# Sixteen gated experts: spreading fourteen rows of combine weights by DMA instead of by TensorE

## The chip, the cores and the metric

The kernel runs on the 8 cores of one Trainium2 chip. Cores 0 to 3 lie on one die, 4 to 7 on the other. Each batch element (there are two) is worked on by four cores. Until the last block all four compute the same 1,024 tokens, so the cores hardly differ before that. The metric is the time on the device of the slowest core, in microseconds. The median of three runs before the change is 415.89 us (413.7 to 415.91).

## The reference, cut to what matters

The reference is a tower of token blocks on 64 features: patch embedding, graph attention, gated experts, attention, experts, a linear-attention encoder, experts, attention, experts. The change touches the first layer of experts only:

```
def _L0_ffn(x, gate_w, gate_b, w1, w2, w3):        # x: layer norm of h, 1024 tokens x 64
    logits = x @ gate_w + gate_b                   # 16 experts
    top2 values and indices, softmax over the two  # the weights of the two chosen experts
    c[token, e] = weight of expert e, 0 if it isn't chosen
    for e in range(16):
        out += c[:, e] * ((silu(x @ w1[e]) * (x @ w2[e])) @ w3[e])   # 64 -> 128 -> 64
h = h + out
```

All 16 experts are computed for all tokens, and `c` has two entries per token that aren't zero. As `x @ w2[e]` is linear, the kernel multiplies the tokens by `c` before that product instead of the result after it.

## The kernel before, in words

**Layout.** The 1,024 tokens lie feature by partition in `xt`, 128 partitions by 512 columns: the even tiles of 128 tokens are on partitions 0 to 63 (64 features), the odd ones on partitions 64 to 127. A product with 64 rows of weights is therefore made as two, one in the upper and one in the lower half of TensorE's rows, which run side by side. Each fp32 matmul stands in the trace as two records.

**The router** (`Router`, run inside `norm_stage`) makes logits, takes the two best and forms the combine weights with the token on the partition. VectorE (`choose`) goes through numbered steps, each for two halves of the tokens; a semaphore `rt_step` counts them. The last steps are: `both`, the sum of the two choices' rows (L1218); `high`, a copy of it rounded to fp32r (L1223); `low`, the remainder of that rounding (L1228). `turn` waits for step number `LAST` and transposes the pairs (L1079) into PSUM. VectorE copies one half of the result to `tw.ct` (L1232), ScalarE the other (L1108), at the end of `exponentials`, behind its silus of the first four experts (`beside_turn`). So `ct` holds, on 128 partitions by 512 tokens, the high and the low part of each expert's row of weights for even and odd tiles. GpSimd (`clear`) builds the selectors (L1116), 128 by 2,048.

**The experts** (`swiglu_experts_stage`). The stage is a block: all engines meet before it and after it. For each expert e there are, on TensorE in this order, which is written out by hand:

1. `spread_over_rows(e + 2)` (L1510): one fp32r product of a selector and `ct`, which puts expert e + 2's row of weights on all partitions, in PSUM bank 7. It waits until VectorE has read the bank's last content.
2. `ups.products(e + 4)` (L1281, from `xt`): the first product of expert e + 4, four records.
3. `ups.weighted_products(e + 1)` (L1281, from `x_xs`): the second one of expert e + 1, from the weighted tokens.
4. the product with `w3` of expert e (L1526), into bank 6, accumulated over all experts.

ScalarE makes silu of the first product (L1307). VectorE makes `x_hid(e)` (L1561, silu times second product) and then the weighted tokens `x_xs(e + 2)` = `xt` times the spread weights (L1551). At the end the sum is copied (L1468), transposed (L1534) and added to `h` (L1573), and the next layer norm begins within the same block (L413 to L436 on VectorE, and L429 on GpSimd).

**Loads in the same stage.** SP issues five DMAs at its start: `mid` and `late`, weights of later layers, each in two halves of 64 partitions (L1494), and `bias_strips`, 4 MB for the next attention (L1495). GpSimd waits for the first four to have landed (L1500) before the first root of the next layer norm (L429). The strips are awaited at the next attention's first use of them (L734).

Of the kernel before, what the change touches and what calls it, by code (L numbers as in the profile page):

```python
# [961 lines left out]
class Router:  # L962
# [5 lines left out]
    def __init__(self, tw, experts, gate, bias, second_softmax, selectors, ups, next_func, hidden=None, own=False,  # L968
                 paired=False, warm=()):
        self.paired, self.warm = paired, warm  # L970
        self.tw, self.E, self.gate, self.bias, self.second = tw, experts, gate, bias, second_softmax
        self.selectors, self.ups, self.next_func, self.hidden = selectors, ups, next_func, hidden
        self.own, self.halves, self.tpg = own, 1 if own else G, NTO if own else TPG
        self.nt, self.w = self.halves * self.tpg, self.tpg * P // (2 if paired else 1)
        self.made, self.step, self.ex, self.turned, self.cleared = (
            tw.counter(x) for x in ("rt_made", "rt_step", "rt_exp", "rt_turned", "rt_cleared"))
        self.hidden_made, self.hidden_kept = tw.counter("rt_hidden_made"), tw.counter("rt_hidden_kept")


        self.GAP = 3  # L980
        self.TURN = 5
        self.SHARE = 8
        self.LAST = 14 if second_softmax else 11

    def after(self, step, b):

# [123 lines left out]
    def clear(self, pool):  # L1110


        pool.memset(self.lg[:, :, :], -3.0e38).then_inc(self.cleared.sem, 1)
        if self.paired:
            pool.memset(self.cp[:, :, :, :, :], 0.0).then_inc(self.cleared.sem, 1)
            pool.tensor_scalar(self.selectors[:, :, :], wide(self.tw.w("pair_rows"), D), 1.0, 1.0, ALU.mult, ALU.mult)  # L1116
        else:
            pool.memset(self.cp[:, :, :, :], 0.0).then_inc(self.cleared.sem, 1)
            pool.tensor_scalar(self.selectors[:, :, :], wide(self.tw.w("expert_rows")[:, 0:self.E], self.selectors.shape[2]),
                               1.0, 1.0, ALU.mult, ALU.mult)  # L1120

    def choose(self, dve):
# [92 lines left out]
        for b in range(self.halves):  # L1215

            wait_step(b, hits + 2)
            done(b, nc.vector.tensor_tensor(both[:, half(b)], c2[:, half(b), 0], c2[:, half(b), 1], ALU.add))  # L1218
        for b in range(self.halves):

            wait_step(b, hits + 3)
            high, whole = self.parts(b, 0)
            done(b, nc.vector.tensor_copy(high.bitcast(F32R), whole))  # L1223
        for b in range(self.halves):

            wait_step(b, hits + 4)
            (low, whole), high = self.parts(b, 1), self.parts(b, 0)[0]
            done(b, nc.vector.tensor_tensor(low, whole, high, ALU.subtract))  # L1228
# [5 lines left out]
    def passed(self):  # L1234
        self.made.passed(self.halves)
        self.step.passed(self.halves * self.LAST)
        self.ex.passed(self.halves * (2 if self.second else 1))
        self.cleared.passed(2)
        self.turned.passed(self.halves)
        if self.hidden:  # L1240
            self.hidden_made.passed(G)
            self.hidden_kept.passed(G)


class SwigluUps:
# [225 lines left out]
def swiglu_experts_stage(tw, h, ups, later, strips, following):  # L1471
# [9 lines left out]
    y_copied, y_ready, y_added = (tw.counter(x) for x in ("x_ycopied", "x_yready", "x_yadded"))  # L1481
    Y, SPREAD = 6, 7
    FINAL = (7, 0)
    with ExitStack() as ctx:
        hid = tw.sb("x0_hid", [P, 2, 2 * BANK], ctx=ctx)
        yt = tw.sb("x0_yt", [P, BANK], ctx=ctx)
        block = ctx.enter_context(nc.Block())

        @block.sync
        def _(sp):  # L1490

            for raw, src in later:
                for half in range(2):
                    sp.dma_start(raw[64 * half:64 * half + 64, :], src).then_inc(tw.later_landed, 16)  # L1494
            sp.dma_start(strips[0][:, :, :], strips[1]).then_inc(tw.strips_landed, 16)  # L1495
# [7 lines left out]
        @block.tensor  # L1503
        def _(pe):
            def spread_over_rows(e):


                if e >= 1:
                    pe.wait_ge(scaled.sem, scaled(e))
                nc.tensor.matmul(ps[:, SPREAD, :], tw.sel128[:, 2 * e:2 * e + 2, :].rearrange("p r d -> p (r d)"), tw.ct[:, :],  # L1510
                                 start=True, stop=True).then_inc(spread.sem, 1)

            spread_over_rows(0)
            ups.products(pe, ups.ahead)
            spread_over_rows(1)
            ups.weighted_products(pe, 0)
            for e in range(E0):
                if e + 2 < E0:
                    spread_over_rows(e + 2)
                if ups.ahead < e + ups.ahead < E0:  # L1520
                    ups.products(pe, e + ups.ahead)
                if e + 1 < E0:
                    ups.weighted_products(pe, e + 1)
                pe.wait_ge(hid_ready.sem, hid_ready(e + 1))
                for r in range(2):
                    mm = nc.tensor.matmul(ps[D * r:D * r + D, Y, :], tw.w("l0_w3")[:, e * D:(e + 1) * D],  # L1526
                                          hid[:, e % 2, r * BANK:(r + 1) * BANK], start=(e == 0), stop=(e == E0 - 1))
                mm.then_inc(down.sem, 1)
            for b in range(G):

                pe.wait_ge(y_copied.sem, y_copied(b + 1))
                for k in range(TPG // 2):
                    c = (TPG // 2 * b + k) * P
                    mm = nc.tensor.transpose(ps[:, FINAL[b], k * P:(k + 1) * P], yt[:, c:c + P], tw.w("ident"))  # L1534
                mm.then_inc(y_ready.sem, 1)
# [8 lines left out]
        def _(dve):  # L1544
            def weight_tokens(e):


                dve.wait_ge(spread.sem, spread(e + 1))
                if e >= 2:
                    dve.wait_ge(up2.sem, up2(e - 1))  # L1550
                nc.vector.tensor_tensor(xs[:, e % 2, :], tw.xt[:, :], ps[:, SPREAD, :], ALU.mult).then_inc(scaled.sem, 1)  # L1551

            weight_tokens(0)
            weight_tokens(1)
# [11 lines left out]
            for b in range(G):  # L1566
                if b == G - 1:
# [1 line left out]
                    dve.wait_ge(y_added.sem, y_added(1))  # L1569
                    following.begin(dve, h)  # L1570
                dve.wait_ge(y_ready.sem, y_ready(b + 1))
                rows = h[:, TPG * b:TPG * b + TPG, :]
                nc.vector.tensor_tensor(rows, rows, ps[:, FINAL[b], 0:TPG * D].rearrange("p (k d) -> p k d", d=D),  # L1573
                                        ALU.add).then_inc(y_added.sem, 1)
    for s in (up, up2, spread, silu, scaled, hid_ready, down):
        s.passed(E0)
    for s in (y_copied, y_ready, y_added):
        s.passed(G)

# [840 lines left out]
def vit_tower_kernel(nc, x, wk, early, mid, late, full, row, toeplitz, qk, out):  # L2420

    with ExitStack() as ctx:
# [42 lines left out]
        with ExitStack() as l0:  # L2465
            tw.early = tw.sb("early", [P, tw.early_lay.n], ctx=l0)
            with ExitStack() as at:
# [6 lines left out]
                                lambda m, t: tw.xn[:, t, :], lambda g: tw.w("ident"), None, "add",  # L2474
                                lambda g, j: h[:, QT * (2 * g + j):QT * (2 * g + j + 1), :],
                                beside=lambda pool: await_weights(tw, pool), following=norm_r0, warm=6)
            tw.ct = tw.sb("ct0", [P, BANK], F32R, ctx=l0)
            tw.sel128 = tw.sb("sel128", [P, E0 * 2, D], F32R, ctx=l0)
            ups = SwigluUps(tw, l0)
            norm_stage(tw, h, router=Router(tw, E0, early_part("l0_gate"), tw.r("l0_gate_b"), False,  # L2480
                                            tw.sel128, ups, ACT.Silu, paired=True), norm=norm_r0)
# [262 lines left out]
```

## Time and profile before

| | |
|---|---|
| median of 3 runs | 415.89 us (413.7 to 415.91) |
| profiled execution: its own time | 412.57 us |
| its span on the slowest core (core 3) | 410.8 us |
| spans of the 8 cores | 404.0 to 410.8 us |
| mean granted TensorE clock, core 3 | 0.930 |
| PE busy | 348.7 us (85%) |
| DVE busy | 210.7 us (51%) |
| ACT busy | 166.8 us (41%) |
| POOL busy | 52.8 us (13%) |
| DMA | 14.84 MB |
| stage of the first experts | about 72.4 to 127 us of the span |

The span runs from the first to the last instruction of the slowest core; the time of the execution is some 1.8 us longer. PE is TensorE's matmuls, PEld its weight loads, DVE VectorE, ACT ScalarE, POOL GpSimd, SP SyncE. Busy times of TensorE are modelled, since matmuls overlap: a matmul's record is longer than the distance to the next one.

### The profile page before, as it was taken

To read this page: it belongs to the slowest core of one execution; us is meant where nothing else is said; L and a number is where in the kernel's file an instruction comes from. 1 tells how busy PE (TensorE), PEld (TensorE's weight loads), DVE (VectorE), ACT (ScalarE), POOL (GpSimd) and SP (SyncE) were. 2 spreads that over 40 slices of the span, in tenths; PEclk is the share of its full clock that TensorE was granted. 3 is DMA by queue.
4 is the path that set the end of the run, shared out by engine and by line. 5 is a ranking of instruction groups with operands and counts; after the bars stand their busy time and mean duration, and the time that the engine had idled before them with its cause. 6 is when DMAs were issued, how large, how long until landed. Compare 5 with 4: busy or idle time off the path is not lost. (4 is left out here: it accounts for less than half of the span.)

```text
span 410.8 us, 5509 instructions; the slowest of 8 cores (404.0 to 410.8 us)
## 1 busy us (share of the span) xinstructions
PE 348.7 (85%) x2019; PEld 199.2 (49%) x2019; DVE 210.7 (51%) x604; ACT 166.8 (41%) x307; POOL 52.8 (13%) x75
## 2 busy tenths in 40 slices
PE   4868998999996899587888998989878779999966
PEld 3543564333324455443665756666533635556533
DVE  1046736655564662665646536464343359666241
ACT  1024725222201694150566365555442057555121
POOL 0010023000002201401421211302200200000210
PEclk9898999999998999799899599999989599999985
DMA  8990000893000000100000000000000000000000
GB/s 167 221 297 37 0 2 2 177 353 104 0 1 0 2 0 2 52 2 0 0 2 0 2 1 2 0 2 0 2 0 0 2 0 1 2 0 2 2 0 6
DMA packets 4326, 14.84 MB, mean 36 GB/s; under 512 B 846, under 2 KB 3278, under 8 KB 3788
## 3 DMA queue, kind: packets, MB, share of 16 engines
q1 hardware_dynamic: 4300, 14.50, 13.7%
q8 instruction: 16, 0.26, 0.3%
q14 instruction: 10, 0.08, 0.1%
HBM read 14.43 MB, written 0.07 MB: 35 GB/s over the span
## 5 line engine op out<-in xcount | busy, mean ns | idle before, releaser
L234 PE MATMUL ps<-idle 128*128 128x512 f32 x141 | 49.2, 481 | 15.2 <-PEq L613 5.3
L429 POOL TENSOR_TENSOR ln_rstd<-ln_widened,minus_half 128x4 f32<-128x4 f32 (+1 forms) x31 | 31.9, 1036 | 209.3 <-DVE ln_widened L422 209.3
L234 PEld LDWEIGHTS ps<-idle 128*128 128x128 f32 x141 | 29.2, 222 | 24.1 <-issue 17.7
L744 DVE TENSOR_REDUCE a_raw_max<-ps 128x1 f32<-128x1024 f32 x24 | 29.4, 1224 | 20.0 <-PE ps L643 19.6
L655 PEld LDWEIGHTS ps<-w_full,a_prob 128*128 128x128 f32 x256 | 28.0, 142 | 23.6 <-ACT a_prob L710 12.5
L655 PE MATMUL ps<-w_full,a_prob 128*128 128x128 f32 x256 | 35.3, 282 | 1.0 <-ACT a_prob L710 0.3
L643 PE MATMUL ps<-xt,a_q 64*128 64x512 f32 x96 | 27.5, 657 | 5.1 <-ACT a_prob L710 3.8
L710 ACT ACTIVATE a_prob<-ps,a_nmax 128x1024 f32<-128x1024 f32 x24 | 26.9, 1121 | 7.4 <-DVE a_nmax L747 7.2
L699 ACT COPY a_prob_t<-ps 128x512 f32<-128x512 f32 x32 | 19.0, 592 | 25.6 <-PE ps L655 25.6
L1307 ACT ACTIVATE x_silus<-ps 128x1024 f32<-128x1024 f32 x16 | 16.2, 1023 | 30.0 <-PE ps L1281 30.0
L1561 DVE TENSOR_TENSOR x_hid<-x_silus,ps 128x1024 f32<-128x1024 f32 x16 | 19.5, 1221 | 16.4 <-PE ps L1281 16.4
L671 PE MATMUL ps<-a_prob_t,a_v 128*64 128x256 f32 x192 | 24.9, 389 | 0.2 <-ACT a_prob_t L699 0.2
L756 DVE COPY a_prob_t<-ps 128x512 f32<-128x512 f32 x24 | 16.4, 684 | 4.3 <-PE ps L655 4.3
L1281 PE MATMUL ps<-xt,early 64*128 64x512 f32 x64 | 17.6, 636 | 0.5 <-ACT x_silus L1307 0.5
L1526 PE MATMUL ps<-x_hid,w_full 128*64 128x512 f32 x64 | 17.3, 618 | 0.4 <-DVE x_hid L1561 0.4
L1281 PE MATMUL ps<-x_xs,early 64*128 64x512 f32 x64 | 16.9, 605 | 0.0
L802 POOL TENSOR_TENSOR h<-h,a_y 128x128 f32<-128x128 f32 x12 | 5.5, 456 | 84.4 <-DVE a_y L786 83.9
L671 PEld LDWEIGHTS ps<-a_prob_t,a_v 128*64 128x64 f32 x192 | 12.3, 136 | 7.6 <-issue 2.7
L643 PEld LDWEIGHTS ps<-xt,a_q 64*128 64x128 f32 x96 | 7.8, 190 | 13.9 <-issue 8.4
L1691 DVE TENSOR_TENSOR xp_hid<-xp_a,ps 128x1024 f32<-128x1024 f32 x7 | 8.5, 1221 | 11.1 <-PE ps L1612 11.0
L1551 DVE TENSOR_TENSOR x_xs<-xt,ps 128x512 f32<-128x512 f32 x16 | 11.0, 688 | 4.0 <-PE ps L1510 4.0
L734 DVE CUSTOM_DVE_ANT_0 a_logits<-ps,bias_strips 128x1024 f32<-128x1024 f32 x8 | 9.8, 1224 | 5.8 <-PE ps L643 5.7
(239 smaller groups left out, 577.5 us busy)
## 6 DMA issues: line engine op xcount, KB each, us to landing
bias_strips<-in_toeplitz SPq DMA_DIRECT2D x1, 4096.0 KB, 22.9
w_full<-in_full SPq DMA_DIRECT2D x1, 2172.5 KB, 21.7
early<-in_early SPq DMA_DIRECT2D x2, 1028.0 KB, 15.0
mid<-in_mid SPq DMA_DIRECT2D x2, 834.0 KB, 8.7
series<-in_x SPq DMA_DIRECT2D x2, 576.0 KB, 8.0
series<-in_x SPq DMA_DIRECT2D x2, 448.0 KB, 11.3
late<-in_late SPq DMA_DIRECT2D x2, 289.0 KB, 11.7
qk_rows<-in_qk SPq DMA_DIRECT2D x1, 512.0 KB, 4.2
```

The costliest lines, as they stand in the source:

```text
L234: self.nc.tensor.matmul(self.ps[:, bank, :], self.idle[:, 0:P], self.idle[:, :], start=True, stop=True)
L429: pool.tensor_tensor(self.rstd[:, t], self.widened[:, t], self.tw.minus_half[:, t], ALU.pow)\
L643: mm = nc.tensor.matmul(ps[:, S_BANK + 2 * (i % 2) + r, :], query(g, j, nt)[row], keys[row, :], start=True, stop=True)
L655: mm = nc.tensor.transpose(ps[:, T_BANK + half, k * P:(k + 1) * P], prob[:, u % 2, (4 * half + k) * P:(4 * half + k + 1) * P], tw.w("ident"))
L671: mm = nc.tensor.matmul(ps[64 * j:64 * j + 64, O_BANK + g % 2, 0:Q], value(members[j], 2 * (w % 4) + w // 4), prob_t[:, g % 2, j, w, :], s ...
L699: nc.scalar.copy(prob_t[:, g % 2, j, 4:8, nt * P:(nt + 1) * P], ps[:, T_BANK + 1, :].rearrange("p (a b) -> p a b", a=4)).then_inc(pt_secon ...
L710: nc.scalar.activation(prob[:, i % 2, :], source, ACT.Exp, bias=nmax[:, i:i + 1], scale=scale, accum_out=total[:, g, nt, j:j + 1]).then_in ...
L744: nc.vector.tensor_reduce(raw_max[:, i:i + 1], source, AX.X, ALU.max, negate=True)\
L756: nc.vector.tensor_copy(prob_t[:, g % 2, j, 0:4, nt * P:(nt + 1) * P], ps[:, T_BANK, :].rearrange("p (a b) -> p a b", a=4)).then_inc(pt_fi ...
L1281: mm = nc.tensor.matmul(tw.ps[:, bank + r, :], tw.early[row, first:first + H0], tokens[row, :], start=True, stop=True)
L1526: mm = nc.tensor.matmul(ps[D * r:D * r + D, Y, :], tw.w("l0_w3")[:, e * D:(e + 1) * D], hid[:, e % 2, r * BANK:(r + 1) * BANK], start=(e = ...
L1561: nc.vector.tensor_tensor(hid[:, e % 2, :], silus[:, e % ups.buffers, :], tw_banks(tw, ups.second_bank(e)), ALU.mult)\
```

## The change

- `tw.ct` and the selectors become plain fp32. `both` is written straight to where the transposes read it; the steps `high` and `low` are gone for this router (`LAST` is 9 instead of 11). Only four selector rows are built instead of 32.
- Experts 0 and 1 still get their weights by a product with a selector, now in fp32.
- For experts 2 to 15, SP issues at the start of the stage two DMAs each, 28 in all, ahead of the loads of `mid`, `late` and the strips. Each reads one row of `ct` (one partition, 512 words, 2 KB) and writes it to 64 partitions of a new tile `x0_rows`. Every expert has a semaphore of its own, which VectorE awaits before it makes the weighted tokens, now from SBUF and not from PSUM.

```diff
-        self.LAST = 14 if second_softmax else 11
+        self.LAST = 14 if second_softmax else 9 if paired else 11
...
+            pool.tensor_scalar(self.selectors[:, :, :], wide(self.tw.w("pair_rows")[:, 0:self.selectors.shape[1]], D),
+                               1.0, 1.0, ALU.mult, ALU.mult)
...
+            if self.paired:
+                done(b, nc.vector.tensor_tensor(self.parts(b, 0)[0], self.by_pair(c2[:, half(b), 0]),
+                                                self.by_pair(c2[:, half(b), 1]), ALU.add))
+            else:
+                done(b, nc.vector.tensor_tensor(both[:, half(b)], c2[:, half(b), 0], c2[:, half(b), 1], ALU.add))
+        for b in range(0 if self.paired else self.halves):
...
+BY_PRODUCT = 2
...
+    spread_landed = {e: nc.alloc_semaphore(f"x0_landed{e}") for e in range(BY_PRODUCT, E0)}
...
+        rows = tw.sb("x0_rows", [P, E0 - BY_PRODUCT, BANK], ctx=ctx)
...
         @block.sync
         def _(sp):
+            for e in range(BY_PRODUCT, E0):
+                for r in range(2):
+                    sp.dma_start(rows[D * r:D * r + D, e - BY_PRODUCT, :],
+                                 tw.ct[D * r + e:D * r + e + 1, :].unsqueeze(1).to_broadcast([1, D, BANK]))\
+                        .then_inc(spread_landed[e], 16)
             for raw, src in later:
...
-                if e + 2 < E0:
+                if e + 2 < BY_PRODUCT:
                     spread_over_rows(e + 2)
...
-                dve.wait_ge(spread.sem, spread(e + 1))
                 if e >= 2:
                     dve.wait_ge(up2.sem, up2(e - 1))
-                nc.vector.tensor_tensor(xs[:, e % 2, :], tw.xt[:, :], ps[:, SPREAD, :], ALU.mult).then_inc(scaled.sem, 1)
+                if e < BY_PRODUCT:
+                    dve.wait_ge(spread.sem, spread(e + 1))
+                    weights = ps[:, SPREAD, :]
+                else:
+                    dve.wait_ge(spread_landed[e], 32)
+                    weights = rows[:, e - BY_PRODUCT, :]
+                nc.vector.tensor_tensor(xs[:, e % 2, :], tw.xt[:, :], weights, ALU.mult).then_inc(scaled.sem, 1)
...
-            tw.ct = tw.sb("ct0", [P, BANK], F32R, ctx=l0)
-            tw.sel128 = tw.sb("sel128", [P, E0 * 2, D], F32R, ctx=l0)
+            tw.ct = tw.sb("ct0", [P, BANK], ctx=l0)
+            tw.sel128 = tw.sb("sel128", [P, BY_PRODUCT * 2, D], ctx=l0)
```

## Rows read from the trace of the kernel before

**Rows 1.** Windows over two periods: PE, PEld, DVE, ACT, POOL busy us (xcount), PEclk, DMA share, GB/s

```profile
81.29:84.65 3.36, 3.36 (x16) 1.07 (x14) 1.91 (x3) 1.02 (x1) 0.00 (x0) 1.00 1.31 290
114.89:117.39 2.50, 2.50 (x12) 0.69 (x10) 1.91 (x3) 0.00 (x0) 0.00 (x0) 1.00 0.00 0
```

**Rows 2.** Timeline of one period: start us, us, engine, line, out<-in, [idle before <-releaser]

```profile
80.45 1.22 DVE L1561 TENSOR_TENSOR x_hid<-x_silus,ps 128x1024 f32<-128x1024 f32 x1 [1.29 <-PE ps L1281]
81.29 0.50 PE L1510 MATMUL ps<-ct,sel 128*128 128x512 f32 x1
81.72 1.13 PE L1281 MATMUL ps<-xt,early 64*128 64x512 f32 x4
81.83 0.69 DVE L1551 TENSOR_TENSOR x_xs<-xt,ps 128x512 f32<-128x512 f32 x1 [0.15 <-PE ps L1510]
82.68 1.02 PE L1281 MATMUL ps<-x_xs,early 64*128 64x512 f32 x4
82.90 1.02 ACT L1307 ACTIVATE x_silus<-ps 128x1024 f32<-128x1024 f32 x1 [2.33 <-PE ps L1281]
83.64 1.08 PE L1526 MATMUL ps<-x_hid,w_full 128*64 128x512 f32 x4
```

**Rows 3.** Timeline of the router's end, to the copies of `ct`

```profile
69.97 0.35 DVE L1218 TENSOR_TENSOR rt_both<-rt_combine 128x64 f32<-128x64 f32 x2
69.98 1.94 ACT L1307 ACTIVATE x_silus<-ps 128x1024 f32<-128x1024 f32 x2 [0.32 <-PE ps L1281]
...
70.78 0.66 PE L1079 MATMUL ps<-w_full,rt_pair 128*128 128x128 f32 x4
...
71.82 0.37 ACT L1108 CAST ct<-ps 128x256 fp32r<-128x256 f32 x1
```

**Rows 4.** Timeline of the stage's start

```profile
72.44 1.10 SPq L1494 DMA_DIRECT2D mid<-in_mid  x2
...
72.48 0.47 PE L1510 MATMUL ps<-ct,sel 128*128 128x512 f32 x1 [1.04 <-PEq L500]
...
74.82 0.57 SPq L1495 DMA_DIRECT2D bias_strips<-in_toeplitz  x1
...
76.75 0.68 DVE L1551 TENSOR_TENSOR x_xs<-xt,ps 128x512 f32<-128x512 f32 x1
```

**Rows 5.** Windows over loads: 64-partition halves (first), 128 partitions (others)

```profile
74.00:82.00 8.00, 8.00 (x32) 2.65 (x32) 5.63 (x7) 2.05 (x2) 0.00 (x0) 1.00 0.93 200
86.00:92.00 6.00, 6.00 (x26) 1.85 (x24) 3.22 (x4) 2.05 (x2) 0.00 (x0) 1.00 1.07 437
26.00:30.00 4.00, 3.02 (x16) 2.01 (x16) 1.42 (x4) 0.81 (x3) 0.00 (x0) 1.00 0.98 408
```

**Rows 6.** DMA issues: out<-in, KB each, median us from issue to landing

```profile
bias_strips<-in_toeplitz SPq DMA_DIRECT2D x1, 4096.0 KB, 22.9
...
late<-in_late SPq DMA_DIRECT2D x2, 289.0 KB, 11.7
...
out_h<-h SPq DMA_DIRECT2D x1, 64.0 KB, 1.6
```

**Rows 7.** The same of two early loads, with their issues in the timeline

```profile
11.03 0.57 SPq L281 DMA_DIRECT2D w_full<-in_full  x1
11.65 0.43 SPq L282 DMA_DIRECT2D w_row<-in_row  x1
...
w_full<-in_full SPq DMA_DIRECT2D x1, 2172.5 KB, 21.7
...
w_row<-in_row SPq DMA_DIRECT2D x1, 333.5 KB, 21.9
```

**Rows 8.** Timeline from the last period to the next attention's first scores

```profile
122.40 1.08 PE L1526 MATMUL ps<-x_hid,w_full 128*64 128x512 f32 x4 [0.37 <-DVE x_hid L1561]
...
125.73 1.05 POOL L429 TENSOR_TENSOR ln_rstd<-ln_widened,minus_half 128x4 f32<-128x4 f32 x1 [58.81 <-DVE ln_widened L422]
...
138.20 1.23 DVE L734 CUSTOM_DVE_ANT_0 a_logits<-ps,bias_strips 128x1024 f32<-128x1024 f32 x1 [1.49 <-PE ps L643]
```

**Rows 9.** Timeline: one VectorE addition from SBUF alone, one with PSUM

```profile
125.48 0.42 DVE L436 TENSOR_TENSOR ln_xc<-h,ln_moments 128x256 f32<-128x256 f32 x1
125.82 0.42 DVE L1573 TENSOR_TENSOR h<-h,ps 128x256 f32<-128x256 f32 x1
```

## What was predicted, before the changed kernel ran

> **What bounds the kernel now.** I read the busy shares first (PE 85%), then windows over the stage that the change touches. In a steady period PE has work in all 3.36 us of 3.36, VectorE in 1.91, ScalarE in 1.02 [rows 1]. The timeline shows what a period is made of: L1510 at 81.29, the first product at 81.72, the second at 82.68, `w3` at 83.64, the next L1510 at 84.65 (81.29 + 3.36). So the spreading slot is 0.43 us, the others 0.96, 0.96 and 1.01; they sum to 3.36 and nothing is waited for. VectorE's `x_hid` is ready at 81.67, some 2 us before its product starts; the silu has 2.33 us of idle time before it [rows 2]. The stage is bound by TensorE's order of work. Without L1510 a period is 2.93 us, still above VectorE's 1.91 and the loop of first product, silu, next first product (81.72 to 82.90, plus 1.02, plus a hand-over: about 2.4 us). In the last periods, without a first product, it falls from 2.50 to 2.07, VectorE's 1.91 being close below.
>
> **The change part by part.**
>
> *Removed: 14 slots of 0.43 us* = 6.0 us on the path. The 14 include two in the short periods, where 0.43 still fits above VectorE.
>
> *Removed: two router steps.* They lie between `both` (ends 70.32) and the transposes (70.78), 0.5 us. But the router ends with ScalarE's copy at 71.82, and that starts when the silus from 69.98 on are through, not when the transposes are (the first half of them is done by 71.1) [rows 3]. What is late next is ScalarE, so I count 0; if that cover were gone it would be at most -0.5. The smaller selector build on GpSimd (it ends at 67, long before) is 0 too.
>
> *Changed: two spreads in fp32.* An fp32 product is two records where L1510 is one, each about 0.43 [rows 2]. Both are at the head of the stage, the first with VectorE waiting for it: 2 x 0.43 = +0.9.
>
> *Changed: the multiply reads SBUF, not PSUM.* An addition of 256 columns takes 0.42 us either way [rows 9]: 0.
>
> *Added: 28 DMAs.* SP issues one in 0.55 to 0.57 us (two took 1.10) [rows 4], so 28 take 16 us, 1.1 per expert, below 2.93: issuing isn't the bound. The first pair for `x0_rows` could land at 72.44 + 0.57 + 1.6 (issue to landing of the small store of `h` [rows 6]) = 74.6 or a little later. It is needed at 76.75 [rows 4], about 0.9 later in the new kernel. So everything hangs on one unknown: how fast a transfer goes whose source is one partition.
>
> Each moves 64 x 2 KB = 131 KB. Rows of such a source don't exist, so bounds:
> - *Low end*: the source doesn't limit, only the 64 partitions written do. Loads in halves of 64 partitions went at 200 GB/s [rows 5]: 0.66 us each, 18 us in all, 1.3 us per expert, hidden. There is a row for it: `w_row`, one row of DRAM given to 128 partitions (333.5 KB), landed 0.8 us behind the 2,172 KB issued just before it (11.65 + 21.9 against 11.03 + 21.7 = 33.5 against 32.7) [rows 7]. But its source isn't SBUF.
> - *High end*: the rate goes with the partitions reached, 200 / 64 = 3.1 GB/s: 42 us each.
> - *Between*: loads to 128 partitions went at 408 and 437 GB/s, to 64 at 200 [rows 5]. The same 16 DMA engines were busy (share 0.93 to 1.07), so it is not the engines that halved the rate but the way into half of the partitions. I read that as parallel lanes into SBUF, as many as engines, eight for each half: 200 / 8 = 25 GB/s per lane. One partition lies on one lane, all 16 engines ask for it there: 131 / 25 = 5.24 us per DMA.
>
> I take 5.24: it is the nearest to rows that concern SBUF, while the low end's row is for DRAM. An expert's two source rows lie in different halves, so on two lanes; an engine has only 8 KB of each transfer to move and can have the next one under way. So an expert gets its rows every p = 5.24 us (side by side), against p = 10.5 (in turn).
>
> The Trainium skill (SBUF — State Buffer, section "Door 1: The DMA port swizzle") says that DMA reaches SBUF through 16 ports of eight partitions each, and that a transfer confined to one of them measured 27.6 GB/s. The first half of this the trace bears out (200 against 437 GB/s), for a single partition no row exists. By 27.6 GB/s p would be 4.75 and the result 443 instead of 449. It is a rule against this change.
>
> *What a slow p costs.* After the last pair landed the tail is serial: multiply 0.69, second product 1.13, `x_hid` 1.22, `w3` 1.08 and about 0.4 of hand-overs = 4.5; from there to the next layer norm's root on GpSimd 125.73 - 123.48 = 2.25 [rows 2, 8]. That gives a root at 72.44 + 1.6 + 14p + 4.5 + 2.25 = 80.8 + 14p. But the root also waits for `mid` and `late`, which now queue behind the 28: before they landed by 73.58 + 12.3 = 85.9 (issue at 73.58, 11.7 the median [rows 6], the later half 0.6 more), now at 85.9 + 14p. The later of the two holds: **root at 85.9 + 14p instead of 125.73, so the shift is 14p - 39.8.** For p = 5.24: 73.4 - 39.8 = **+33.6 us**, of which 28.5 are the experts and 5.1 GpSimd's wait, with VectorE's normalizing and all engines at the block's end behind it. The strips (landed 74.82 + 22.9 = 97.7, now 171.1) are needed at 138.20 + 33.6 = 171.8 [rows 4, 6, 8]: just in time, +0. The 6.0 saved and 0.9 added on TensorE don't show, since it waits. It would then idle 2.3 us of each 5.24. Should its clock fall to 1.2 GHz there, 2.93 us of work become at most 5.9, i.e. +0.6 per expert, 8.7 in all, of which 5.1 is covered by the landing: at most +3.6.
>
> **Sum.** On the profiled execution's own time: 412.57 + 33.6 = 446.2. That execution (span 410.8) is 3.3 us, 0.8%, below the median; on the median 415.89 + 33.6 = 449.5. I say 449.
>
> **The rivals.**
>
> *Source not limiting: faster.* Speaks for it: `w_row` [rows 7]. Against: rows 5. The price is 0.9 - 6.0 = -5.1: **410.8** (407 to 413). It decides for p below 2.84, where 14p - 39.8 crosses zero.
>
> *In turn, not side by side.* The halves of `mid` and `late`, issued within 2 us, together went at 200 GB/s and not at 400 [rows 5]: two transfers to different halves did not add up. There each engine had far more than 8 KB per transfer, which is why I put it second. p = 10.5: 147 - 39.8 = +107, **523**; with partial overlap anything from 449 up.
>
> The Trainium skill (SBUF — State Buffer, section "Can I just issue two DMAs to hit both halves?") states that two such transfers gained 6% together. By its two figures p is 2 x 4.75 / 1.06 = 9.0, the result 502.
>
> *Between.* A lane gives more than I think to one row, or three lanes are busy at once: p about 3, shift 0 to +5: **416 to 420**.
>
> *Worse than a lane.* One partition gives less than the lane's 25 GB/s: half of it and side by side gives the 523 above, in turn 670.
>
> **How the numbers follow.** One lane, side by side or nearly (437 to 475): 0.42. In turn or mostly (475 to 525): 0.18. Worse: 0.07. Between, within 0.5% (2 us, about what a measurement of this kernel can tell from no change): 0.04; just above it: 0.03. Source not limiting: 0.26. Faster 0.26, same 0.04, slower 0.70. The range has to reach the faster case, 408, and most of "in turn", 515; what is left out is "worse", the top of "in turn" and a little below 408. The likeliest case's own range is 437 to 475.
>
> **What would show it.** In the changed kernel's profile:
> - L1551 of experts 2 to 15 waits for the DMA (idle before it, released by the `x0_rows` issues); its starts lie p apart. Near 2.9 apart with no such wait: faster case. 5 apart: mine. 10: in turn.
> - DMA GB/s in the stage: 2 x 131 KB / p = 50 (mine), 25 (in turn), about 200 for the first 18 us (faster).
> - The root L429 behind the landing of `late`, not right behind its L422; L734 with no wait for the strips, or a short one.
> - The router's end: L1108 still starts at about 71.8, the first L1510 at 72.5, now with two records.
> - Wrong if an early pair lands within 2 us of its issue while L1551 still waits for later ones: then it would be something other than the source's rate, such as SP's issuing.

## The result, and the profile after

The changed kernel takes **445.83 us** (median of 10 runs, 441.43 to 463.01) against 415.9 for the kernel before in the same rounds: a ratio of **1.0703, with the interval 1.0641 to 1.0765**, 29.9 us more. The ratio is taken over the executions in which neither die fell into the slower state that some executions of any kernel show; the two medians are over all ten. The forecast was 449 us, slower. The profiled execution took 442.52 us (before: 412.57, so +29.95), its slowest core 440.8 (core 4). All rows of the kernel after are of core 4.

VectorE's instructions in the stage, from the timeline (start us, us, engine, line, out<-in, [idle before <-releaser]). L1573 is the weighting of the tokens, L1551 before:

```profile
73.60 0.69 DVE L1573 TENSOR_TENSOR x_xs<-xt,ps 128x512 f32<-128x512 f32 x1 [1.93 <-PE ps L1526]
75.72 0.69 DVE L1573 TENSOR_TENSOR x_xs<-xt,ps 128x512 f32<-128x512 f32 x1 [1.43 <-PE ps L1526]
83.28 0.69 DVE L1573 TENSOR_TENSOR x_xs<-xt,x_rows 128x512 f32<-128x512 f32 x1 [5.21 <-DMA x_rows<-ct]
86.64 0.69 DVE L1573 TENSOR_TENSOR x_xs<-xt,x_rows 128x512 f32<-128x512 f32 x1 [1.53 <-DMA x_rows<-ct]
...
133.85 0.69 DVE L1573 TENSOR_TENSOR x_xs<-xt,x_rows 128x512 f32<-128x512 f32 x1 [3.00 <-DMA x_rows<-ct]
138.62 0.69 DVE L1573 TENSOR_TENSOR x_xs<-xt,x_rows 128x512 f32<-128x512 f32 x1 [2.95 <-DMA x_rows<-ct]
142.83 0.69 DVE L1573 TENSOR_TENSOR x_xs<-xt,x_rows 128x512 f32<-128x512 f32 x1 [2.38 <-DMA x_rows<-ct]
149.39 0.17 DVE L422 TENSOR_SCALAR ln_widened<-ln_moments 128x4 f32<-128x4 f32 x1
```

Every one of the fourteen waits for its rows (the page's line below has all of them). From 83.28 to 142.83 there are 13 distances: p = 59.55 / 13 = **4.58 us** an expert, where the period was 3.36 [rows 1]. Over the eight cores p is 4.55 to 4.66. The first pair is late: 10.9 us after its issue.

SP's queue, same view:

```profile
72.42 63.82 SPq L1505 DMA_DIRECT2D x_rows<-ct  x28
136.29 4.89 SPq L1510 DMA_DIRECT2D mid<-in_mid  x2
141.22 1.29 SPq L1510 DMA_DIRECT2D late<-in_late  x2
142.56 0.84 SPq L1511 DMA_DIRECT2D bias_strips<-in_toeplitz  x1
```

The 28 issues take 63.82 us, 2.28 each, where the issues of before took 0.55 [rows 4]. Now the windows before and after the first landing (columns as in [rows 1]), and two lines of the profile's page, the wait of all fourteen and the issues with their median to landing:

```profile
72.42:83.28 10.86, 7.27 (x24) 2.00 (x24) 2.60 (x3) 2.05 (x2) 0.00 (x0) 0.98 0.81 42
83.28:142.83 59.55, 45.55 (x144) 11.21 (x144) 23.71 (x27) 10.23 (x10) 0.00 (x0) 0.84 0.88 63
```

```profile
L1573 DVE TENSOR_TENSOR x_xs<-xt,x_rows 128x512 f32<-128x512 f32 x14 | 9.7, 693 | 41.0 <-DMA x_rows<-ct 41.0
x_rows<-ct SPq DMA_DIRECT2D x28, 128.0 KB, 9.0
```

The sixteen DMA engines are busy for 0.88 of the time and move 63 GB/s, where the same share gave 200 to 437 [rows 5]. So I read them as held up in their transfers, not short of work. TensorE has idle stretches, and the granted clock of the window is 0.84: part of the products run at the lower of its two levels.

Start and end of the stage, from the timeline; they answer to [rows 3, 4] and [rows 8]:

```profile
71.80 0.37 ACT L1108 COPY ct<-ps 128x256 f32<-128x256 f32 x1
...
72.47 1.10 PE L1526 MATMUL ps<-ct,sel 128*128 128x512 f32 x2 [1.04 <-PEq L500]
73.49 1.13 PE L1289 MATMUL ps<-xt,early 64*128 64x512 f32 x4
...
146.38 1.08 PE L1542 MATMUL ps<-x_hid,w_full 128*64 128x512 f32 x4 [0.38 <-DVE x_hid L1583]
...
154.42 1.02 POOL L429 TENSOR_TENSOR ln_rstd<-ln_widened,minus_half 128x4 f32<-128x4 f32 x1 [89.02 <-DMA late<-in_late]
...
167.56 1.23 DVE L734 CUSTOM_DVE_ANT_0 a_logits<-ps,bias_strips 128x1024 f32<-128x1024 f32 x1 [1.49 <-PE ps L643]
```

The root on GpSimd is released by the landing of `late` at 154.42. VectorE's L422 had ended at 149.56: 4.9 us of wait. L734 starts 29.4 us later than before and waits for a product, not for the strips. On the eight cores the stretch from the stage's first spread to the root is 80.2 to 82.3 us (53.2 before), and from the root to the end of the span 278.5 to 286.4 (278.4 to 285.1 before). The whole loss lies in this one stage. In what follows, "start to root" is that first stretch.

### The profile page after: what moved, and what is told of

Same layout as the page of the kernel before. It is cut to its first block and busy times, and to the rows that moved or that the text cites. A ratio compares the mean times of both kernels' runs of the same rounds, so it can differ in the third digit from the quotient of the medians.

```text
span 440.8 us, 5509 instructions; the slowest of 8 cores (433.3 to 440.8 us)
## 1 busy us (share of the span) xinstructions
PE 355.8 (81%) x2007; PEld 198.7 (45%) x2007; DVE 209.3 (47%) x600; ACT 166.4 (38%) x307; POOL 51.3 (12%) x75
## 5 line engine op out<-in xcount | busy, mean ns | idle before, releaser
L744 DVE TENSOR_REDUCE a_raw_max<-ps 128x1 f32<-128x1024 f32 x24 | 29.4, 1224 | 18.4 <-PE ps L643 18.0
L1289 PE MATMUL ps<-x_xs,early 64*128 64x512 f32 x64 | 21.2, 748 | 17.2 <-DVE x_xs L1573 17.2
L643 PE MATMUL ps<-xt,a_q 64*128 64x512 f32 x96 | 26.6, 636 | 5.1 <-ACT a_prob L710 3.8
L1573 DVE TENSOR_TENSOR x_xs<-xt,x_rows 128x512 f32<-128x512 f32 x14 | 9.7, 693 | 41.0 <-DMA x_rows<-ct 41.0
L1542 PE MATMUL ps<-x_hid,w_full 128*64 128x512 f32 x64 | 20.8, 735 | 0.9 <-DVE x_hid L1583 0.9
L1289 PEld LDWEIGHTS ps<-x_xs,early 64*128 64x128 f32 x64 | 6.0, 220 | 31.5 <-DVE x_xs L1573 29.3
L1289 PE MATMUL ps<-xt,early 64*128 64x512 f32 x64 | 18.6, 670 | 0.5 <-ACT x_silus L1315 0.5
## 6 DMA issues: line engine op xcount, KB each, us to landing
bias_strips<-in_toeplitz SPq DMA_DIRECT2D x1, 4096.0 KB, 22.3
```

The costliest lines, as they stand in the source:

```text
L643: mm = nc.tensor.matmul(ps[:, S_BANK + 2 * (i % 2) + r, :], query(g, j, nt)[row], keys[row, :], start=True, stop=True)
L744: nc.vector.tensor_reduce(raw_max[:, i:i + 1], source, AX.X, ALU.max, negate=True)\
L1289: mm = nc.tensor.matmul(tw.ps[:, bank + r, :], tw.early[row, first:first + H0], tokens[row, :], start=True, stop=True)
```

## The experiments

### Which property of the transfers sets their pace

The rates to be explained: 2 x 131 KB in 4.58 us is 57 GB/s, 28.6 from each of two source partitions.

**e2: another source, nothing else changed.**

```diff
-                                 tw.ct[D * r + e:D * r + e + 1, :].unsqueeze(1).to_broadcast([1, D, BANK]))\
+                                 tw.ct[D * r:D * r + D, :])\
```

> The changed kernel, but each of the 28 transfers reads 64 different partitions of ct (partition p to partition p) instead of one partition 64 times; bytes and number of transfers are unchanged, the weights that reach the experts are not the reference's. Theory A: 200 GB/s, 0.66 us each, time about 411 us. Rival B (SP needs 2.3 us per transfer): 445 us. Rival C (SBUF to SBUF is slow as such, 57 GB/s): 445 us.

Measured, in one run: 408.91 us. Window in the stage, and the page's line of the issues:

```profile
76.00:90.00 14.00, 13.46 (x56) 4.15 (x56) 9.71 (x11) 3.67 (x5) 0.00 (x0) 1.00 0.89 204
```

```profile
x_rows<-ct SPq DMA_DIRECT2D x28, 128.0 KB, 2.3
```

Same count, same bytes, same destinations, same queue: 204 GB/s instead of 63, landing after 2.3 us instead of 9.0, SP issues all 28 in 17.82 us, and no L1573 waits. So the slow pace, and with it SP's slow issuing, comes from 64 partitions being filled out of one.

**e3: both transfers of an expert from the same partition.**

```diff
-                                 tw.ct[D * r + e:D * r + e + 1, :].unsqueeze(1).to_broadcast([1, D, BANK]))\
+                                 tw.ct[e:e + 1, :].unsqueeze(1).to_broadcast([1, D, BANK]))\
```

> The changed kernel, but both transfers of an expert read the same partition e of the lower half (the odd tiles get the even tiles' weights, so the result isn't the reference's). Theory A: one source instead of two, 27 to 28 GB/s in all, 9.4 to 9.8 us per expert instead of 4.6 to 4.9; by 14p - 39.8 the shift is 92 to 97 us instead of 30, time 507 to 513 us. Rivals B and C: 445 us as before.

Measured, in one run: 499.65 us. Window from the first to the last landing, and the page's line:

```profile
84.01:199.62 115.61, 62.96 (x144) 13.93 (x144) 23.67 (x26) 10.23 (x10) 0.00 (x0) 0.68 0.89 33
```

```profile
x_rows<-ct SPq DMA_DIRECT2D x28, 128.0 KB, 17.4
```

115.61 / 13 = 8.9 us an expert, almost twice 4.58: 262 KB in that time is 29.5 GB/s from one partition. So in the change two rows in different halves really were read side by side, and one source partition gives 28 to 30 GB/s however it is paired. The theory with a limit common to all transfers (445 us) falls. The time is below the 507 to 513 expected, because 8.9 us is below the 9.4 to 9.8 taken for an expert.

**e1: neighbouring experts' rows further apart**, on partitions 4e and 64 + 4e instead of e and 64 + e.

```diff
-                                 tw.ct[D * r + e:D * r + e + 1, :].unsqueeze(1).to_broadcast([1, D, BANK]))\
+                                 tw.ct[D * r + 4 * e:D * r + 4 * e + 1, :].unsqueeze(1).to_broadcast([1, D, BANK]))\
```

(with the router's write to `rt_pair` and the selector rows laid out to match)

> The changed kernel, but the router puts expert e's row of weights on partition 4e of each half instead of partition e, so that the rows of neighbouring experts lie four partitions apart. Same 28 transfers, same bytes, same order, same waits. Theory A (the way out of the one source partition limits, and partitions some way apart have ways of their own): the four or five transfers in flight no longer share one way; the 28 take 14 to 30 us instead of 69, none is waited for after the first pair, the time is that of TensorE's order, about 411 us. Rival B (SP or its queue needs 2.3 us for each such transfer, wherever its source lies) and rival C (a transfer from SBUF to SBUF is slow as such): no difference, 445 us.

Measured: 436.34 us, ratio 1.055 (1.0501 to 1.0598). Window from the first to the last landing on core 0:

```profile
82.08:136.97 54.89, 41.33 (x144) 9.93 (x144) 23.69 (x27) 10.23 (x10) 0.00 (x0) 0.95 0.88 68
```

p = 54.89 / 13 = 4.22 (3.85 to 4.22 over the cores). Neither 411 nor 445: spreading the rows alone gains 8% of the pace. Either the lanes aren't what limits, or through this one queue too few transfers are under way to use several lanes. The next three runs make a table of two by two with this one.

**e8 and e12: rows apart as in e1, and the odd experts' transfers issued by GpSimd** (the same kernel on two chips). Against e1:

```diff
-            for e in range(BY_PRODUCT, E0):
+            for e in range(BY_PRODUCT, E0, 2):
...
+            for e in range(BY_PRODUCT + 1, E0, 2):
+                for r in range(2):
+                    pool.dma_start(rows[D * r:D * r + D, e - BY_PRODUCT, :],
+                                   tw.ct[D * r + 4 * e:D * r + 4 * e + 1, :].unsqueeze(1).to_broadcast([1, D, BANK]))\
+                        .then_inc(spread_landed[e], 16)
```

> The kernel of e1 (rows four partitions apart), with the transfers of the odd experts issued by GpSimd instead of SP, so that each DMA engine has two queues to serve, whose transfers read four different source rows at a time. Theory A1 (in e1 the 16 engines go through the one queue in step, so that only the pair in flight counts and the rows of later experts are asked for too late): with two queues in step up to four source rows are read at once, 110 GB/s instead of 63 to 69, 2.1 to 2.4 us per expert: time 411 to 420. Rival A2 (the limit is per half of the partitions or in the reading side as such, not per source partition): as e1, about 436.

> The kernel of e8 (rows four partitions apart, odd experts by GpSimd's queue), timed, on the chip of e11. By its one look the stage took 55.5 to 57.5 us to the root against 53.2 before, and yet the time was 431.6. Theory A (the longer rest was that look's lower clock on some cores): the ratio is 1.00 to 1.02, about 416 to 423 us, and the time after the root is as before, 278 to 285. Theory B (the stretches of idle TensorE at the stage's start lower the granted clock for what follows in every run): the ratio is 1.03 to 1.05, and root to end is 290 or more on the slowest core.

**e11: the same two queues, rows next to each other as in the change.**

> The changed kernel with one edit: the transfers of the odd experts are issued by GpSimd, those of the even ones by SP; the sources stay as in the change, on neighbouring partitions 2..15 and 66..79. With rows four partitions apart and the same two queues the pace was at most 2.8 us an expert; with one queue and the same neighbouring rows 4.58. Theory A (the source's partitions that lie together share one path, whichever queue asks): the pace stays 4.2 to 4.6 us, start of the stage to the root about 75, and the time about 443 to 446 us. Theory B (it is one queue's order that lets only one expert's pair be read at a time, wherever the rows lie): the pace falls to 2.3 to 2.8, start to root 55 to 58 as with rows apart, the time under 432 us.

Windows of e11 on core 0:

```profile
73.00:80.00 7.00, 6.46 (x24) 1.71 (x22) 2.60 (x3) 1.02 (x1) 7.00 (x14) 1.00 0.86 28
80.00:90.00 10.00, 0.26 (x2) 0.00 (x0) 0.00 (x0) 1.02 (x1) 0.33 (x1) 0.64 0.94 73
90.00:105.00 15.00, 8.62 (x24) 2.33 (x24) 3.65 (x4) 2.05 (x2) 0.00 (x0) 0.73 0.79 77
```

and of e12 on core 0:

```profile
73.00:80.00 7.00, 6.46 (x24) 1.71 (x22) 2.60 (x3) 1.02 (x1) 6.82 (x13) 1.00 0.81 68
80.00:90.00 10.00, 3.45 (x12) 0.80 (x8) 3.17 (x4) 1.02 (x1) 0.59 (x2) 0.65 0.91 200
90.00:105.00 15.00, 15.00 (x58) 4.74 (x56) 8.46 (x10) 4.09 (x5) 0.00 (x0) 0.89 0.86 68
```

The last number is GB/s. One queue: 63 with rows together, 68 apart. Two queues: 73 to 77 together, **200** apart. So both are needed: rows on different lanes, and GpSimd's queue beside SP's. GpSimd issues its fourteen in 7.4 us without being held back, SP its fourteen in 31.4 (e12, until 104.1) and 51.0 (e11). Which queue brings the gain stands in the DMA view of e12, core 0, from 80 to 90 us (queue, packets, MB, share of the 16 engines' time; `q0` is GpSimd's and is there only in runs in which GpSimd issues transfers):

```profile
q0 software_dynamic: 545, 1.48, 70.3%
q1 hardware_dynamic: 319, 0.52, 21.1%
```

GpSimd's queue moves 148 GB/s and SP's 52, no more than it moves alone; in e11 the same view has 0.54 and 0.20 MB. So the gain isn't shared out over two queues: GpSimd's alone moves what five lanes of 28.6 give, and SP's does so in no run with one source row per transfer. GpSimd has all its transfers issued by then and SP only some four under way, which may be the reason; no run separates that from other differences of the two queues. From 90 to 105 in e12, when GpSimd's transfers are nearly through, the rate is again the 68 of e1, 0.93 of the 1.02 MB in SP's queue. All 28 through GpSimd's queue was not run; at 148 GB/s, the rate of this window, an expert's 262 KB would take 1.8 us by estimate, less than TensorE's 2.9.

The Trainium skill ("DMA: Bandwidth & Descriptors", section "Issuing engines are not separate DMA queues") says that starting DMAs from several engines saves only the time of the issuing. The trace doesn't agree for this pattern: 200 GB/s against 68 with the same rows. The port table of the Trainium skill (SBUF — State Buffer, section "Door 1: The DMA port swizzle"), by which partitions 4e of neighbouring experts lie on different ports and partitions e mostly don't, fits the difference of 77 and 200.

The times: e11 440.5 us, ratio 1.0636 (1.0547 to 1.0724), start to root 73.9 to 77.1. The start to root is theory A's and the time 3 us below it, but there is no even pace: on core 0 expert 2 could start at 90.44 and expert 4 only at 110.83, after which TensorE set the pace. e8 gave 431.63 us where 411 to 420 was expected (two runs), e12 a median of 425.15 against 416.83 before on its chip (no interval; by the medians 1.020). The pace in both is TensorE's (2.9 us); start to root is 55.5 to 57.5 in e8, 55.8 to 58.6 in e12, 2 to 5 above 53.2. The first pair is waited for 5.7 to 8.0 us in e12 (core 0: until 86.33), and a second wait soon after costs up to 4.4 more. But from the root to the end e8 has 279.6 to 299.8 us and e12 280.5 to 293.3, where before has 278.4 to 285.1. On e8's core 0 it stands right behind the stage (window from the root to L734):

```profile
129.95:148.46 18.51, 13.52 (x51) 8.27 (x53) 5.51 (x16) 3.73 (x6) 4.22 (x5) 0.55 0.08 32
```

18.5 us at a granted clock of 0.55, where before took 12.5 [rows 8]. On e12's core 1 the low clock (0.76) lies in the last 89 us instead. So e12's ratio lies at the edge of theory A, while the 293.3 us after the root on its slowest core are theory B's. Runs without an idle stretch at the stage's start have such values on some cores too (292.7 in e7, 293.1 in e9), so the idle stretch is not shown to be the cause; what lowers the clock after the stage is left open.

### What the removed and the added work on TensorE is worth

**e4: no transfers at all.**

```diff
-                    dve.wait_ge(spread_landed[e], 32)
-                    weights = rows[:, e - BY_PRODUCT, :]
+                    weights = tw.xt[:, :]
```

(and the 28 issues taken out)

> The changed kernel without the 28 transfers and without the waits for them: experts 2 to 15 multiply the tokens by the tokens themselves (a tile of SBUF of the same size as the weights' rows), which leaves the spreading of fourteen rows out of the computation. This is what TensorE's side of the change is worth when nothing is waited for: 14 slots of 0.43 us less, two fp32 products of 0.43 more each: 5.1 us below the kernel before, about 410.8 us, ratio 0.988. If the saved slots are lost elsewhere (a wait for VectorE or ScalarE takes their place), it is about 415.

Measured: 410.62 us, ratio 0.9916 (0.988 to 0.9951). Timeline:

```profile
73.37 1.10 PE L1521 MATMUL ps<-ct,sel 128*128 128x512 f32 x2 [1.04 <-PEq L500]
74.40 1.13 PE L1289 MATMUL ps<-xt,early 64*128 64x512 f32 x4
75.45 1.13 PE L1521 MATMUL ps<-ct,sel 128*128 128x512 f32 x2
76.51 1.99 PE L1289 MATMUL ps<-x_xs,early 64*128 64x512 f32 x8
...
82.97 1.13 PE L1289 MATMUL ps<-xt,early 64*128 64x512 f32 x4
...
85.89 1.13 PE L1289 MATMUL ps<-xt,early 64*128 64x512 f32 x4
```

The period is 85.89 - 82.97 = 2.92, as worked out. Start to root is 48.84 on cores 0 to 3 (49.7 on the others), so the slots are worth 53.24 - 48.84 = 4.4, against 5.1 in the forecast's sum. From the head of the stage the rest comes out: an fp32 spread takes 74.40 - 73.37 = 1.03 and 76.51 - 75.45 = 1.06, i.e. 1.05 for the two records and not 0.86. So it costs 2 x 0.62 = 1.24 more than two fp32r ones. With 4.4 left, 5.6 must have gone: 13 slots of 0.43, not 14; I take the missing one to be at the head, where TensorE waits for VectorE anyway.

**e7: all sixteen spreads as fp32 products, no transfers** (`BY_PRODUCT = 16`).

> The changed kernel with all 16 experts' weights spread by fp32 products on TensorE and no transfer (BY_PRODUCT 16): the change's other half alone (fp32 ct and selectors, two router steps fewer). Each spreading slot is 0.86 us instead of 0.43. If the steady period is TensorE's and the router's saved steps lie under ScalarE's silus: 16 x 0.43 = +6.9 us, or 1.2 less where the first slots are hidden: +5.7 to +6.9, 419.6 to 420.8 against 413.9. If the router's two steps did count, 0.5 less.

Measured: 431.11 us against 420.91; the runs of before on this chip scattered from 413.57 to 442.72, so I read the stage and not the ratio. Timeline of one period:

```profile
95.92 1.13 PE L1525 MATMUL ps<-ct,sel 128*128 128x512 f32 x2
96.97 1.13 PE L1289 MATMUL ps<-xt,early 64*128 64x512 f32 x4
97.15 0.69 DVE L1572 TENSOR_TENSOR x_xs<-xt,ps 128x512 f32<-128x512 f32 x1 [0.85 <-PE ps L1525]
```

The slot is 96.97 - 95.92 = 1.05, the period 3.98 against 3.36, start to root 63.2: +10 = 16 x 0.62. The expectation (+5.7 to +6.9) had taken 0.43 more per slot and is wrong by that term.

### Who waits for the loads behind the 28

**e6: `mid`, `late` and the strips issued from ScalarE's queue**, so that they don't stand behind the 28.

```diff
-            for raw, src in later:
-                for half in range(2):
-                    sp.dma_start(raw[64 * half:64 * half + 64, :], src).then_inc(tw.later_landed, 16)
-            sp.dma_start(strips[0][:, :, :], strips[1]).then_inc(tw.strips_landed, 16)
...
+            for raw, src in later:
+                for half in range(2):
+                    act.dma_start(raw[64 * half:64 * half + 64, :], src).then_inc(tw.later_landed, 16)
+            act.dma_start(strips[0][:, :, :], strips[1]).then_inc(tw.strips_landed, 16)
```

> The changed kernel, but mid, late and the strips are issued from ScalarE's queue at the start of the stage instead of from SP behind the 28 transfers. If of the +30 us about 5 (154.4 - 149.6 in the changed kernel's trace) are GpSimd's wait for late and the rest is the experts' wait for their rows: 5 us less than the changed kernel, about 441 against 446, with the root L429 right behind its L422. If the loads from DRAM, now side by side with the 28, slow these by their share of the engines' time (6.3 MB at 200 to 437 GB/s are some 20 us of engine time, of which the slow transfers may cede part at no loss): between 441 and 461. The first pair lands later than at 10.3 us after its issue in both cases.

Measured: 447.91 us, ratio 1.074 (1.0409 to 1.1072): not told apart from the change. The trace tells more. The root is now released by VectorE, on all cores:

```profile
158.47 1.05 POOL L429 TENSOR_TENSOR ln_rstd<-ln_widened,minus_half 128x4 f32<-128x4 f32 x1 [87.59 <-DVE ln_widened L422]
```

The wait of 4.9 us is gone, but the stage's own work (to the end of the last product with `w3`) ends later, 76.1 to 79.7 us after its start instead of 74.7 to 75.9. I put that down to the 6 MB of loads that now share the engines with the 28; no run separates it. Start to root is 78.4 to 81.9 against 80.2 to 82.3: of the 5 us about 1 is won.

### A way that beats both kernels

**e5: over DRAM.** The 16 rows of each half are stored in DRAM (64 KB in all), and ten loads bring them back to 64 partitions each. `w_row` [rows 7], the row of the forecast's rival, suggests that many partitions can be filled fast from one row of DRAM.

```diff
+PARTS = ((2, 3), (3, 5), (5, 8), (8, 12), (12, 16))
...
+            for r in range(2):
+                sp.dma_start(tw.shelf[r], tw.ct[D * r:D * r + E0, :]).then_inc(shelved, 16)
+            sp.wait_ge(shelved, 32)
+            for first, last in PARTS:
...
+                    sp.dma_start(rows[D * r:D * r + D, first - BY_PRODUCT:last - BY_PRODUCT, :]
+                                 .rearrange("p e c -> p (e c)"),
+                                 tw.shelf[r, first:last, :].rearrange("e c -> (e c)").partition_broadcast(D))\
+                        .then_inc(spread_landed[first], 16)
```

> The changed kernel, but SP first stores the 32 rows of ct to DRAM (two transfers of 32 KB), waits for them, and then loads the 14 experts' rows from there, each row repeated over 64 partitions, in ten transfers (experts 2 / 3-4 / 5-7 / 8-11 / 12-15, two halves each); mid, late and strips follow. Theory A (one partition of SBUF as source was the limit): DRAM as source isn't, as w_row showed; 3.67 MB to 64 partitions at a time at 200 GB/s are 18 us, all ahead of their use after the first; first rows at about 77.5 to 78.5, needed at 78.0. The time is that of the kernel without transfers (3.5 below before, measured) or up to 1 us more: 410 to 411.5 against 413.9, ratio 0.990 to 0.995: a version that beats both. Rival (reading one row 64 times is slow whatever memory it lies in): 440 us or more.

Measured: 418.83 us against 420.91, on the chip of e7 and with no ratio for the same reason. Start to root is 48.84 to 51.0; expert 3 waits up to 3.95 us for a load of two experts that needn't have been so large.

**e9: the first loads small**, `PARTS = ((2, 3), (3, 4), (4, 5), (5, 7), (7, 10), (10, 16))`.

> e5 with the loads cut finer at the start (experts 2 / 3 / 4 / 5-6 / 7-9 / 10-15): in e5 the multiply for expert 3 waited up to 4 us for the pair 3-4, as the first loads from DRAM came at 125 to 164 GB/s. From the stage's start to the next layer norm's root: 53.2 us before, 48.8 without transfers (e4), 49.8 to 51.0 in e5. Expected 49.0 to 50.0, so 3.2 to 4.2 below before, ratio 0.990 to 0.992. If the first loads are late for another reason than their size (the store and its wait), it stays at 50 and more, ratio 0.993 to 0.995.

Measured: 412.52 us against 416.13, ratio **0.9877 (0.9818 to 0.9935)**. Timeline of core 0:

```profile
72.00 0.79 SPq L1506 DMA_DIRECT2D x_shelf<-ct  x2
74.06 7.49 SPq L1510 DMA_DIRECT2D x_rows<-x_shelf  x12
...
77.94 0.69 DVE L1580 TENSOR_TENSOR x_xs<-xt,x_rows 128x512 f32<-128x512 f32 x1 [0.29 <-DMA x_rows<-x_shelf]
79.84 0.69 DVE L1580 TENSOR_TENSOR x_xs<-xt,x_rows 128x512 f32<-128x512 f32 x1
```

The store, its landing and the wait cost 2.06 us (72.00 to 74.06), and the first rows are there 0.29 us late; all others are in time on this core, and on the others a second wait takes up to 1.25 us. TensorE has work meanwhile: start to root is 48.84 on all eight cores, the value of e4 without any transfer and a little under the 49.0 to 50.0 expected.

**e10: over DRAM, and the first four experts by fp32r products**, so that nothing waits and no fp32 slot is paid. The router's steps `high` and `low` come back, a third copy with the whole row is brought along, and ScalarE copies it to SBUF at the stage's start.

```diff
-BY_PRODUCT = 2
-PARTS = ((2, 3), (3, 4), (4, 5), (5, 7), (7, 10), (10, 16))
+BY_PRODUCT = 4
+PARTS = ((4, 5), (5, 6), (6, 8), (8, 11), (11, 16))
...
+            nc.scalar.copy(whole[:, :].rearrange("p (g c) -> p g c", g=G), ps[:, 5:7, 0:BANK // G]).then_inc(whole_made.sem, 1)
```

> e9, but with the kernel before's fp32r products for the first four experts (high and low rows, the two router steps are back), and beside them the whole rows, which ScalarE copies at the stage's start to a tile of their own, from which SP stores them to DRAM for the other twelve (BY_PRODUCT 4). Theory from e7 (a spreading slot in fp32 takes 1.05 us, in fp32r 0.43; the fp32 products at the head cost 2 x 0.62): stage to root 53.2 - 12 x 0.43 = 48.1 us if the rows, needed from expert 4 on, are there in time; 5.1 below before, ratio 0.988. If the router's two steps weren't hidden under ScalarE's silus, the stage starts 0.5 us later.

Measured: 413.01 us against 416.13, ratio **0.9838 (0.9767 to 0.9909)**. Timeline:

```profile
72.01 0.31 DVE L1233 CAST rt_pair<-rt_pair 128x64 fp32r<-128x64 f32 x2
72.23 0.36 DVE L1238 TENSOR_TENSOR rt_pair<-rt_pair 128x64 f32<-128x64 f32 x2
72.55 0.66 PE L1084 MATMUL ps<-w_full,rt_pair 128*128 128x128 f32 x4
...
73.58 0.37 ACT L1113 CAST ct<-ps 128x256 fp32r<-128x256 f32 x1
```

Start to root is 48.05 on every core, 5.2 less than before and 0.8 less than e9. Both versions beat both kernels, the one before by 1.2 and 1.6%, with intervals that end below 1; the two intervals overlap, and only the stage's length ranks them.

## Why the prediction came out, and where its steps missed

The stated range, 408 to 515 us, is so wide that it holds the faster case too. What the result bears out is the likeliest case, one lane and side by side, with its own range of 437 to 475 and its chance of 0.42.

*The bound, and what follows from it.* Right. The transfers' pace took TensorE's place, as [rows 5] had suggested and the rival with `w_row` [rows 7] had not; e2 and e3 show that it is the source. `w_row` was a true row, but for DRAM, and e9 is that rival's time in the end: the source there doesn't limit.

*The lane's rate.* Mis-sized: 25 GB/s was taken, 28.6 measured, so p is 4.58 and not 5.24. The 27.6 GB/s of the Trainium skill (SBUF — State Buffer, section "Door 1: The DMA port swizzle") was nearer, and e3's 29.5 from a single partition is of that size.

*Side by side, not in turn.* Right, by e3: a common source doubles p. The rule of the Trainium skill (SBUF — State Buffer, section "Can I just issue two DMAs to hit both halves?"), by which the result was 502 us, doesn't hold for these transfers: 57 GB/s from two source rows against 29.5 from one.

*The first pair.* Missed. By the formula it lands at 72.44 + 1.6 + 5.24 = 79.28; it came at 83.28, +4.0. The formula gave the first pair the whole path, but SP had by then issued further pairs: in these 10.86 us 42 GB/s moved 456 KB, and the pair has 262. The rate in this window was also lower than the 63 of the next; no run gives the reason. That the two misses nearly cancel is luck: the last pair was due at 147.4 and came at 142.8 (13 x 0.66 = 8.6 early by the pace, 4.0 late by the first).

*SP's issuing.* Missed: 28 at 0.57, 16 us, was forecast; it took 63.8. It follows from the slow transfers: with a fast source the same 28 take 17.8 (e2). `mid` was issued at 136.29 and not at about 88, and the sum held all the same, since the formula had put the loads' bytes behind all of the rows; the number was right by another way.

*GpSimd's wait for `late`.* Right in kind and size: 4.9 measured, 5.1 forecast. As a term that could be taken back it is smaller, about 1 us (e6).

*The sum.* Forecast shift 14 x 5.24 - 39.8 = 33.6. With the root at 154.42 it is 28.7, of which 23.9 are the experts (28.5 forecast) and 4.8 the wait; L734 comes 29.4 later and the execution's time is 29.95 longer. The last half microsecond I have not traced.

*TensorE's work.* Removed 6.0 and added 0.9 were forecast, which don't show in the change but do in e4: 5.6 and 1.24. The fp32 spread was mis-sized (1.05 and not 0.86), and one slot had no worth.

*Router, SBUF operand, strips.* As forecast: L1108 starts at 71.80 (71.82 before), the multiply takes 0.69, and the strips (issued at 142.56, 22.3 to landing) are there 2.7 us before L734.

*The clock.* It did fall (0.84 in the window), at no price that shows: at each of the fourteen L1573 VectorE has nothing left to do and waits, 1.53 us at the least, and the tail from the last landing to the end of `w3` is 147.46 - 142.83 = 4.6 us, 4.5 in the forecast. An upper end of +3.6 had been given for it.

## What to carry to other kernels

A transfer from SBUF that repeats one partition over many is limited by that partition, whatever the sixteen engines could carry: price it by the source's rate (here 28.6 GB/s, 4.6 us for 131 KB), not by the destination's. If a row must go to many partitions, store it once in DRAM and load it from there, with the first loads small: here that brought the saved 4.4 us in full (e9), where the direct way lost 29.9. Rows on other partitions alone help little while all transfers go through SP's queue (4.22 us instead of 4.58, e1). And before a load is put behind a slow one, ask who awaits it; moving it to another queue gives back only what the engines have to spare.

## What the runs showed of the hardware that I had not expected

- SP is held while it issues when transfers are slow: 0.64 us each with landing at 2.3 (e2), 2.28 with 9.0 (after), 4.18 with 17.4 (e3, 117.08 us for 28). Landing over distance is 3.6, 3.9 and 4.2: about four of these transfers are under way at a time. GpSimd's queue issued fourteen in 7.4 us at 0.53 each in the same stage, not held (e8, e11, e12).
- Two queues with rows on different lanes gave 200 GB/s, where one queue gave 63 to 68 and two with neighbouring rows 73 to 77. Of the 200, GpSimd's queue carried 148 and SP's 52 (e12, 80 to 90 us). That SP's four transfers in flight are the reason why e1 gained so little is my reading; no run changed that number.
- The same repeated rows, read from 64 KB of DRAM, came at the rate of e2: 204 GB/s on e9's slowest core from 76 to 90 us (187 to 224 over the cores), with the loads of one expert landing 4.7 us after their issue (3.0 to 5.0).
- An fp32 spread takes 1.05 us in a stream where the fp32r one takes 0.43.
